# A vision block on eight cores: the front rebuilt around weight-mixed projections, seven PSUM banks and a plain fp32 gate/up

## The chip, the cores and the metric

The kernel runs on the 8 NeuronCores of one Trainium2 chip, each core on its own 8 of the 64 images, without any exchange between cores. The metric is the device time of the slowest core in microseconds, median over runs. The profiled execution is one run; its rows come from the slowest of its cores, core 6, unless another is named.

## What is computed

Per image, a patch embedding with a class token and positions (37 tokens of 256 channels), one RWKV-like mixing block on the layer-normed tokens, and one gated feed-forward block whose activations and weights are both quantised to FP4 in blocks of 16:

```python
h = concat([cls, patches @ W.T + b]) + pos_enc
u = layernorm(h)
xt = layernorm(u) * ln_w + ln_b                  # eps 1e-5 both times
prev = xt shifted by one token (zero for token 0)
K = (xt*mk + prev*(1-mk)) @ Wk.T                 # V with mv, Wv the same
R = sigmoid((xt*mr + prev*(1-mr)) @ Wr.T)
S_t = S_{t-1} * sigmoid(decay) + K_t             # scan over tokens
h = h + u + (R * (S*exp(first) + K) * V) @ Wo.T
x = layernorm(h)
q = fp4_quant_dequant                            # scale = max|block|/6, grid 0 .5 1 1.5 2 3 4 6
h = h + q(silu(q(x) @ q(w_gate).T) * (q(x) @ q(w_up).T)) @ q(w_down).T
```

## The kernel before

**Tiling.** A core has 296 tokens in three tiles of 111, 111 and 74 tokens (whole images). For the channel-major part (k, v, r, the scan) tile 0 is group 0 (111 columns) and tiles 1 and 2 are group 1 (185 columns).

**Order.** Nothing is scheduled by a tool: each engine has a hand-written list of calls at the end of its block, and executes it strictly in that order; semaphores make it wait. PSUM banks go round among jobs in two lists, `A_ORDER` (embedding, turned z, r, k, v, output product) over banks 5, 6 and 7, and `B_ORDER` (turned weights, gate/up, down) over banks 0 to 3. Bank 4 holds block maxima.

**Quantisation.** Each FP4 unit u runs through steps on several engines, always in this order: `block_max`, `block_scale`, `block_inverse`, `scaled` (VectorE), `magnitude` (ScalarE, line 529), `magic` (VectorE, 734), then round (317), back (323) and the multiply with the scale (`dequant`, 329), each on VectorE or GpSimd as the lists say. Units 0 to 3 are gate/up weights (three of 768 elements per partition, unit 3 with 512), 4 and 5 the down weights (704 each), 6 to 8 the FFN inputs of the three tiles, 9 to 17 pieces of the hidden activations. `round_fused` and `back_fused` are VectorE's own form.

**Front.** SP's queue loads gate/up part 0, half the embedding weight, patches 0, the other half, `pos_enc` and `pos_add`, part 1, patches 1 and 2, parts 2 and 3, the mixing weights, the down weights. TensorE runs a burst of products on the identity (`warm`, 8 of them; each plain fp32 product is two records in the trace), embeds a tile in six products, and adds the positions by a product with the identity (line 1049), for which GpSimd first adds `pos` and `pos_b` (356). Statistics on VectorE (769 to 782), small steps on GpSimd (`ln1_small`, line 335), then on ScalarE `norm` (461), `residual` (469) and, after a turn on TensorE, `affine` (479).

**k, v, r.** r is weight-mixed: `scale_weights` (483) multiplies the columns of Wr with mr and 1 - mr, and `project` (1059) adds own and previous tokens by products with both. k and v are token-mixed: ScalarE's `own_part` (492) writes xt times mk, VectorE's `mix` (785, line 793) adds the previous token's part, and four products with the unscaled weight follow (1084). Then on VectorE `scan`, `sum_and_key`, `times_value`, `times_receptance` (798 to 831), and on TensorE the output product `mix_out` (1088), whose statistics (838 to 849), GpSimd's `ln3_small` (335) and ScalarE's `x_norm` (515) give the FFN input of a tile.

**Gate and up.** The weights are turned on TensorE (1180) and kept as two fp32r tensors: the high part (573), and the rest that a product with the negative identity (1192) leaves in the bank (581). The inputs are split in the same way (1106, 1118, 536, 545). `gate_up` (1123, line 1138) then takes three fp32r products per 128 channels: high x high, high x low, low x high.

## Time and profile before

| | us |
|---|---|
| median of 3 runs (79.47 to 80.31) | 79.73 |
| the profiled execution | 79.76 |
| its span, core 6; all cores 76.2 to 77.7 | 77.7 |
| PE busy, VectorE busy | 62.9, 59.0 |
| ScalarE busy, GpSimd busy | 44.0, 45.8 |

A span runs from a core's first to its last instruction; some 2 us lie around it in the device time. The page has the busy time of each engine, its line of 40 slices (1.94 us each, busy tenths) and groups of instructions by source line. The other views used are instructions in order of time, windows, and the chain of waits that ended last. PE stands for TensorE, DVE for VectorE, ACT for ScalarE, POOL for GpSimd.

### The profile page before, as it was taken

How to read it: one execution, taken by the hardware profiler on the slowest of the kernel's cores; microseconds unless marked ns; L12 is line 12 of the kernel's file. 1: busy time of each engine (PE TensorE's matmuls, PEld its weight loads, DVE VectorE, ACT ScalarE, POOL GpSimd, SP SyncE). 2: the span in 40 equal slices, each digit the busy share in tenths (PEclk: the TensorE clock that was granted, in tenths of full speed). 3: DMA queues.
4: the chain of work that ended last, by engine and by line, in shares of the span. 5: the costliest groups of instructions: out<-in, count | busy, mean ns of one | idle time of the engine just before them, and what ended most of it. 6: DMA issues, size and time to landing. Idle time of an engine off the chain costs nothing. (4 is left out here: it accounts for less than half of the span.)

```text
span 77.7 us, 1174 instructions; the slowest of 8 cores (76.2 to 77.7 us)
## 1 busy us (share of the span) xinstructions
PE 62.9 (81%) x332; PEld 50.4 (65%) x332; DVE 59.0 (76%) x158; ACT 44.0 (57%) x128; POOL 45.8 (59%) x82
## 2 busy tenths in 40 slices
PE   0990399999994925899987399799999999999930
PEld 0980377788693914898887297678878578555510
DVE  0085604199999999999999979679999999996020
ACT  4999000019969690485992897996865654333200
POOL 6100049562899998076358699922858998984000
PEclk9999999999999999759999999999999999999996
DMA  0969999998100000000000000000000000020201
GB/s 11 292 153 245 273 318 326 361 315 297 75 0 0 13 0 0 0 8 0 0 0 0 0 0 0 0 0 8 0 0 0 0 0 0 0 59 0 59 0 39
DMA packets 2405, 5.54 MB, mean 71 GB/s; under 512 B 440, under 2 KB 1120, under 8 KB 2272
## 3 DMA queue, kind: packets, MB, share of 16 engines
q1 hardware_dynamic: 2256, 5.47, 23.8%
q8 instruction: 2, 0.03, 0.2%
q10 hardware_dynamic: 144, 0.01, 0.1%
q14 instruction: 3, 0.02, 0.1%
HBM read 5.18 MB, written 0.30 MB: 71 GB/s over the span
## 5 line engine op out<-in xcount | busy, mean ns | idle before, releaser
L1045 PE MATMUL bank<-w_t,patch_t 128*111 128x256 f32 (+1 forms) x36 | 11.0, 468 | 3.2 <-DMA patch_t<-in_patches 3.2
L1138 PE MATMUL bank<-gu_t,x_dqt 128*111 128x512 f32 (+3 forms) x54 | 12.8, 383 | 0.0
L1045 PEld LDWEIGHTS bank<-w_t,patch_t 128*111 128x111 f32 (+1 forms) x36 | 7.5, 212 | 5.9 <-DMA patch_t<-in_patches 3.5
L1138 PEld LDWEIGHTS bank<-gu_t,x_dqt 128*111 128x111 f32 (+1 forms) x54 | 8.4, 164 | 2.3
L1168 PE MATMUL bank<-dn_t,h_dqt 128*111 128x256 f32 (+3 forms) x36 | 9.1, 386 | 0.0
L707 DVE TENSOR_REDUCE bank<-gu_nat 128x48 f32<-128x768 f32 (+1 forms) x4 | 3.5, 890 | 7.0 <-DMA gu_nat<-in_w_gate_up 7.0
L529 ACT ACTIVATE q_abs<-gu_nat 128x768 bf16<-128x768 f32 (+1 forms) x4 | 3.2, 794 | 9.8 <-DVE gu_nat L726 9.8
L1084 PE MATMUL bank<-mixed,att_t 128*128 128x111 f32 (+1 forms) x32 | 5.6, 323 | 3.0 <-DVE mixed L793 2.0
L734 DVE TENSOR_SCALAR q_abs<-q_abs 111x256 bf16<-111x256 bf16 (+5 forms) x15 | 6.9, 459 | 1.2 <-ACT q_abs L529 0.9
L1030 PE MATMUL bank<-ident 128*128 128x128 f32 x30 | 5.7, 360 | 2.0 <-POOL cst L344 2.0
L1084 PEld LDWEIGHTS bank<-mixed,att_t 128*128 128x128 f32 x32 | 4.9, 205 | 3.4 <-issue 3.3
L793 DVE SCALAR_TENSOR_TENSOR mixed<-xt,one_minus,mixed 128x108 f32<-128x108 f32 (+1 forms) x8 | 6.7, 882 | 0.0
L1168 PEld LDWEIGHTS bank<-dn_t,h_dqt 128*111 128x111 f32 (+3 forms) x36 | 5.3, 164 | 2.1 <-issue 1.1
L1030 PEld LDWEIGHTS bank<-ident 128*128 128x128 f32 x30 | 5.2, 266 | 2.0 <-POOL cst L344 2.0
L329 POOL TENSOR_TENSOR hid<-hid,q_scale 111x256 f32<-111x256 f32 (+3 forms) x9 | 5.5, 620 | 1.7 <-DVE hid L753 1.0
L329 POOL TENSOR_TENSOR gu_nat<-gu_nat,q_scale 128x768 f32<-128x768 f32 (+1 forms) x4 | 5.5, 1385 | 1.0 <-DVE gu_nat L323 0.9
L356 POOL TENSOR_TENSOR pos<-pos,pos_b 128x256 f32<-128x256 f32 x1 | 0.7, 722 | 8.5 <-DMA pos_b<-in_pos_add 8.5
L529 ACT ACTIVATE q_abs<-hid 111x256 bf16<-111x256 f32 (+3 forms) x9 | 3.5, 398 | 3.8 <-DVE hid L726 3.8
L720 DVE RECIPROCAL bank<-q_scale 111x16 f32<-111x16 f32 (+6 forms) x18 | 5.4, 306 | 0.2
L317 POOL TENSOR_TENSOR gu_nat<-gu_nat,q_abs 128x768 f32<-128x768 f32 (+1 forms) x3 | 4.4, 1480 | 1.8 <-DVE q_abs L734 1.8
L317 POOL TENSOR_TENSOR dn_nat<-dn_nat,q_abs 128x704 f32<-128x704 f32 x2 | 3.3, 1638 | 3.3 <-DVE q_abs L734 3.3
L317 POOL TENSOR_TENSOR hid<-hid,q_abs 111x256 f32<-111x256 f32 (+2 forms) x7 | 4.8, 696 | 0.5 <-DVE q_abs L734 0.2
(107 smaller groups left out, 160.4 us busy)
## 6 DMA issues: line engine op xcount, KB each, us to landing
gu_nat<-in_w_gate_up SPq DMA_DIRECT2D x3, 384.0 KB, 8.4
att_t<-in_w_mix SPq DMA_DIRECT2D x1, 1024.0 KB, 11.6
w_t<-in_w_embed SPq DMA_DIRECT2D x2, 384.0 KB, 6.8
dn_nat<-in_w_down SPq DMA_DIRECT2D x1, 704.0 KB, 12.6
patch_t<-in_patches SPq DMA_DIRECT2D x2, 333.0 KB, 7.9
gu_nat<-in_w_gate_up SPq DMA_DIRECT2D x1, 256.0 KB, 9.2
...
```

The source lines that it names most:

```text
L317: engine.tensor_tensor(v, v, q_abs[u][0:n, :], ALU.add).then_inc(s_q[u], 1)
L329: engine.tensor_tensor(blocks(v), blocks(v), q_scale[u][0:n, :].unsqueeze(2).broadcast_to([n, nb, BLK]), ALU.mult).then_inc(s_q[u], 1)
L529: nc.scalar.activation(q_abs[u][0:n, :], value[u], ACT.Abs, scale=MAGIC).then_inc(s_q[u], 1)
L707: nc.vector.tensor_reduce(q_max[u][0:n, :], blocks(value[u]), AX.X, ALU.max, apply_absolute_value=True).then_inc(s_q[u], 1)
L720: nc.vector.reciprocal(q_inv[u][0:n, :], q_scale[u][0:n, :]).then_inc(s_q[u], 1)
L734: nc.vector.tensor_scalar(q_abs[u][0:n, :], q_abs[u][0:n, :], 1.5 * MAGIC, None, ALU.max).then_inc(s_q[u], 1)
L793: nc.vector.scalar_tensor_tensor(own, prev, one_minus[:, m, k:k + 1], own, ALU.mult, ALU.add).then_inc(s_mixed, 1)
L1030: nc.tensor.matmul(banks[bank][:, 0:P], ident[:, :], ident[:, :], start=True, stop=True)
L1045: nc.tensor.matmul(ps[0:n, 0:C], patch_t[:, at:at + n], w_t[:, c, :], start=(c == 0), stop=False)
L1084: last = nc.tensor.matmul(ps[:, d * w:(d + 1) * w], att_t[:, m, k, d * P:(d + 1) * P], mixed[:, m, k, lo:hi], start=(k == 0), stop=(k == K ...
L1138: last = nc.tensor.matmul(ps[0:n, 0:2 * cn], x_dqt[a][:, j, k, 0:n], gu_t[w][:, k, 2 * c0:2 * (c0 + cn)], start=(k == a == w == 0), stop=( ...
L1168: last = nc.tensor.matmul(ps[0:n, 0:C], h_dqt[0:rows, j, c, 0:n], dn_t[0:rows, c, :], start=(c == 0), stop=(c == IC - 1))
```

## The change

- **Burst.** `WARM` goes from 8 to 22 products. The other two places with `keep_busy` go.
- **Positions.** One tensor of 74 rows (37 of `pos_enc`, 37 of class token and bias) is loaded instead of two of 128 rows. GpSimd makes a 74 x 111 selection matrix with a memset and four selects, and a product with it adds both rows of each token.
- **k, v, r.** All three are weight-mixed. `own_part` and `mix` go; `scale_weights` runs for k, v and r; the order is k, v, r in group 0 and k, v, r in group 1.
- **Banks.** Each of seven banks has its own list of jobs.
- **Gate and up.** The split in high and low goes with all its products and copies; one plain fp32 product per 128 channels is left.
- **Loads.** Patches 1 ahead of part 1, the mixing weights ahead of part 3.
- **Silu table.** Loaded ahead of the first magnitude.
- **Lists.** The order on all four engines is new in the front. On GpSimd, `ln1_small` moves ahead of the multiply of the unit before it, and `ln3_small(0)` ahead of units 3, 4 and 5.

```diff
-WARM = 8
+WARM = 22
+BANK_JOBS = {
+    0: [("wt", 0, 0), ("wt", 1, 0), ("wt", 2, 0), ("wt", 3, 0), ("xt", 0), ("xt", 1), ("xt", 2), ("ht", 0, 1),
+        ("ht", 1, 1), ("ht", 2, 2)],
+    1: [("wt", 0, 1), ("wt", 1, 1), ("wt", 2, 1), ("wt", 3, 1), ("gu", 0, 1), ("gu", 1, 1), ("gu", 2, 2)],
+    2: [("em", 0), ("k", 0), ("wo", 0), ("gu", 0, 0), ("gu", 1, 0), ("gu", 2, 1), ("dn", 2)],
+    3: [("em", 1), ("v", 0), ("wo", 1), ("gu", 0, 2), ("gu", 1, 2), ("dn", 0)],
+    5: [("em", 2), ("zt", 2), ("v", 1), ("dt", 1), ("dt", 2), ("ht", 0, 0), ("ht", 1, 0), ("ht", 2, 0)],
+    6: [("zt", 0), ("zt", 1), ("k", 1), ("dt", 3), ("dt", 0), ("ht", 0, 2), ("ht", 1, 2), ("ht", 2, 1)],
+    7: [("r", 0), ("r", 1), ("wo", 2), ("gu", 2, 0), ("dn", 1)],
+}
...
@@ SP
             load_positions()
+            load_patches(1)
             load_part(1)
-            load_patches(1)
             load_patches(2)
             load_part(2)
+            load_mixing()
             load_part(3)
-            load_mixing()
             load_down()
...
@@ GpSimd
-            def positions():
-                pool.wait_ge(s_par, 32)
-                nc.gpsimd.tensor_tensor(pos[:, :], pos[:, :], pos_b[:, :], ALU.add).then_inc(s_pos, 1)
+            def selection():
+                nc.gpsimd.memset(select[:, :], 0.0).then_inc(s_select, 1)
+                for n, image in enumerate(SELECT_IMAGES):
+                    pool.wait_ge(s_select, n + 1)
+                    nc.gpsimd.affine_select(out=select[:, :], in_=select[:, :], compare_op=ALU.not_equal, fill=1.0,
+                                            base=image * T, pattern=[[-1, TI * T]],
+                                            channel_multiplier=1).then_inc(s_select, 1)
...
             constants()
-            positions()
+            selection()
             back_by_m(0)
+            ln1_small(0)
             dequant(0)
-            ln1_small(0)
+            ln1_small(1)
             round_by_m(1)
-            ln1_small(1)
+            ln1_small(2)
             dequant(1)
-            ln1_small(2)
             round_by_m(2)
             back_by_m(2)
             dequant(2)
+            ln3_small(0)
+            round_by_m(3)
+            round_by_m(4)
+            dequant(3)
+            back_by_m(4)
+            dequant(4)
             round_by_m(5)
-            round_by_m(3)
+            ln3_small(1)
             dequant(5)
-            dequant(3)
-            ln3_small(0)
-            round_by_m(4)
-            back_by_m(4)
-            ln3_small(1)
-            dequant(4)
             ln3_small(2)
             dequant(7)
...
@@ ScalarE, the new list
+            load_vectors(); decay_tables(); first_factors(); silu_table()
+            magnitude(0); norm(0); residual(0); magnitude(1); affine(0); norm(1); residual(1)
+            weights_out(0, 0); weights_out(0, 1); scale_weights(0); magnitude(2); scale_weights(1)
+            norm(2); residual(2); affine(1); scale_weights(2); affine(2); magnitude(3); receptance(0)
+            weights_out(1, 0); weights_out(1, 1); magnitude(4); x_norm(0); keep_residual(0)
+            magnitude(5); magnitude(6); weights_out(2, 0); weights_out(2, 1); receptance(1)
+            weights_out(3, 0); weights_out(3, 1); x_out(0); x_norm(1); keep_residual(1)
...
@@ VectorE, the new list from round_by_m(0)
+            round_by_m(0); embed_stats(0); embed_mean(0); embed_variances(0)
+            block_max(1); block_scale(1); block_inverse(1); scaled(1); block_max(2)
+            embed_stats(1); embed_mean(1); embed_variances(1); magic(1)
+            block_scale(2); block_inverse(2); scaled(2); embed_stats(2); embed_mean(2); embed_variances(2)
+            block_max(3); block_scale(3); block_inverse(3); back_by_m(1)
+            scan(0); scaled(3); sum_and_key(0); magic(2); times_value(0)
+            block_max(4); block_scale(4); block_inverse(4); magic(3); times_receptance(0); scaled(4)
+            block_max(5); block_scale(5); block_inverse(5)
+            mixing_stats(0); mixing_mean(0); mixing_variance(0); scan(1); scaled(5); magic(4)
+            block_max(6); block_scale(6); block_inverse(6); scaled(6); sum_and_key(1); back_by_m(3)
+            round_fused(6); back_fused(6); dequant(6); times_value(1); magic(5); times_receptance(1)
+            back_by_m(5); mixing_stats(1); mixing_mean(1); mixing_variance(1); mixing_stats(2); block_max(7)
...
@@ TensorE
-                    for a, w in ((0, 0), (0, 1), (1, 0)):
-                        last = nc.tensor.matmul(ps[0:n, 0:2 * cn], x_dqt[a][:, j, k, 0:n],
-                                                gu_t[w][:, k, 2 * c0:2 * (c0 + cn)],
-                                                start=(k == a == w == 0), stop=((k, a) == (KC - 1, 1)))
+                    last = nc.tensor.matmul(ps[0:n, 0:2 * cn], x_dqt[:, j, k, 0:n], gu_t[:, k, 2 * c0:2 * (c0 + cn)],
+                                            start=(k == 0), stop=(k == KC - 1))
...
@@ TensorE, the new list
+            warm(); embed(0); embed(1); turn_z(0); turn_weights(0); embed(2); turn_z(1)
+            project(0, 'k'); project(0, 'v'); turn_z(2); project(0, 'r'); turn_weights(1)
+            project(1, 'k'); mix_out(0); project(1, 'v'); turn_weights(2); project(1, 'r'); turn_weights(3)
+            turn_x(0); mix_out(1); mix_out(2); gate_up(0, 0); gate_up(0, 1); turn_x(1); gate_up(0, 2)
+            turn_down(1); turn_down(3); turn_down(2); turn_down(0); gate_up(1, 0)
...
```

The new lists of ScalarE, VectorE and TensorE are set here several calls to a line; in the kernel each has its own.

## Rows read from the trace of the kernel before

**Rows 1.** The page: span, busy time by engine, VectorE's slices, the mixing instructions.
```profile
span 77.7 us, 1174 instructions; the slowest of 8 cores (76.2 to 77.7 us)
PE 62.9 (81%) x332; PEld 50.4 (65%) x332; DVE 59.0 (76%) x158; ACT 44.0 (57%) x128; POOL 45.8 (59%) x82
DVE  0085604199999999999999979679999999996020
L793 DVE SCALAR_TENSOR_TENSOR mixed<-xt,one_minus,mixed 128x108 f32<-128x108 f32 (+1 forms) x8 | 6.7, 882 | 0.0
```

**Rows 2.** VectorE in order of time: start, us, line, operation, [idle before].
```profile
15.17 0.43 DVE L769 BATCH_NORM_STATS2 stats<-bank 111x6 f32<-111x256 f32 x1 [2.24 <-PE bank L1049]
...
26.86 2.64 DVE L793 SCALAR_TENSOR_TENSOR mixed<-xt,one_minus,mixed 128x108 f32<-128x108 f32 x2
...
36.62 0.71 DVE L793 SCALAR_TENSOR_TENSOR mixed<-xt,one_minus,mixed 128x180 f32<-128x180 f32 x2
...
40.43 0.42 DVE L838 BATCH_NORM_STATS2 stats<-bank 111x6 f32<-111x256 f32 x1
...
48.84 0.43 DVE L707 TENSOR_REDUCE bank<-u 111x16 f32<-111x256 f32 x1 [0.34 <-ACT u L515]
```

**Rows 3.** Windows: busy by engine, PEclk (granted clock), DMA share, GB/s.
```profile
28.00:32.00 4.00, 1.70 (x13) 1.58 (x14) 4.00 (x5) 1.01 (x4) 2.87 (x2) 0.99 0.00 0
32.00:36.00 4.00, 4.00 (x18) 4.00 (x18) 3.96 (x9) 3.46 (x7) 2.22 (x2) 0.58 0.01 4
...
40.00:44.00 4.00, 2.33 (x16) 2.17 (x16) 3.87 (x12) 2.28 (x10) 2.42 (x5) 1.00 0.00 0
```

**Rows 4.** TensorE in order of time: the burst and the first tile's embedding.
```profile
2.00 3.78 PE L1030 MATMUL bank<-ident 128*128 128x128 f32 x16 [2.00 <-POOL cst L344]
8.96 5.46 PE L1045 MATMUL bank<-w_t,patch_t 128*111 128x256 f32 x12 [3.18 <-DMA patch_t<-in_patches]
```

**Rows 5.** TensorE of core 5 in order of time, the same embedding.
```profile
8.41 1.55 PE L1045 MATMUL bank<-w_t,patch_t 128*111 128x256 f32 x6 [2.62 <-DMA patch_t<-in_patches]
10.44 1.55 PE L1045 MATMUL bank<-w_t,patch_t 128*111 128x256 f32 x6 [0.48 <-DMA w_t<-in_w_embed]
```

**Rows 6.** ScalarE in order of time: first weight scaling, and what follows the fourth.
```profile
19.82 0.54 ACT L489 ACTIVATE own_w<-att_t,vec 128x256 f32<-128x256 f32 x1
...
21.42 0.86 ACT L529 ACTIVATE q_abs<-gu_nat 128x768 bf16<-128x768 f32 x1
```

**Rows 7.** TensorE in order of time: r of group 0, the first output product.
```profile
25.33 0.37 PE L1072 MATMUL bank<-xt,own_w 128*128 128x111 f32 x2
...
27.10 0.51 PE L1056 MATMUL bank<-ident,z 111*128 111x111 f32 x4
...
36.76 1.12 PE L1095 MATMUL bank<-att_t,rkv 128*111 128x256 f32 x4
37.71 0.60 PE L1099 MATMUL bank<-hu,ident 111*111 111x256 f32 x2
```

**Rows 8.** The chain of waits that ended last, from GpSimd rounding unit 4 on.
```profile
43.58 1.77 POOL dn_nat L317
45.35 0.07 issue
45.41 1.54 POOL dn_nat L323
46.95 0.86 POOL ln L335 x2
...
48.24 0.56 ACT u L515
```

**Rows 9.** GpSimd in order of time: rounding of unit 3.
```profile
35.30 1.16 POOL L317 TENSOR_TENSOR gu_nat<-gu_nat,q_abs 128x512 f32<-128x512 f32 x1 [0.23 <-DVE q_abs L734]
```

**Rows 10.** In order of time: a gate/up group, the last two, and VectorE's last reading.
```profile
55.44 1.62 PE L1138 MATMUL bank<-gu_t,x_dqt 128*111 128x512 f32 x6
...
61.55 2.65 PE L1138 MATMUL bank<-gu_t,x_dqt 128*74 128x512 f32 x12
...
67.00 0.34 DVE L856 TENSOR_TENSOR hid<-bank,silu 74x192 f32<-74x192 f32 x1
```

293 lines of the change are left out of this document (88 added, 205 removed), and 5 rows, old and new, of the table B_ORDER.

## Prediction

> **What bounds the kernel now.** I read the page first. VectorE is busy 59.0 of 77.7 us, and its line of slices is nearly full from slice 8 to slice 36 (about 16 to 72 us) with one thin place in the middle [rows 1]. PE's busy share is larger, but it moves little when PE waits, so I went on to VectorE's instructions in order of time. There the reader is to see four marks: the first statistics at 15.17, the token mixing (`mix`, line 793) at 26.86, the statistics of the first output product at 40.43, and the first maximum of the second FFN input (unit 7) at 48.84 [rows 2]. From 48.84 to the end the kernel is a fixed tail of 77.7 - 48.84 = 28.9 us in which VectorE hardly waits. So a change in the front is worth what it does to that last mark, plus what it does to the tail itself. The windows then show where TensorE falls to half clock: busy 1.70 us of 28 to 32, then a granted clock of 0.58 from 32 to 36 [rows 3], though 40 to 44, with 2.33 us busy, stays at 1.00.
>
> **Embedding.** Before, core 6 runs its 12 records of the first tile from 8.96 in 5.46 us, at 1.2 GHz, after a burst of 16 records that began at 2.00 and took 3.78 (0.236 each) [rows 4]. Core 5 ran the same records at 2.4 GHz, 6 in 1.55 us, and then had to wait for the second half of the weight until 10.44 [rows 5]. That is the floor: 10.44 + 1.28 (six starts 0.213 apart) + 0.66 for the position product = 12.4. The new burst has 44 records from 2.00. With the clock up for the last 28 of them (half of 0.236 each) it ends at 9.1; with only the last 14, at 10.7, and then the statistics start at 10.7 + 2.56 + 0.66 = 13.9. I take 12.9 for the slowest core, nearer the DMA floor, as the tile itself needs no burst to have ended before 9.3: 2.3 us won against 15.17, bounds 1.3 and 2.8. The selection costs GpSimd a memset and four selects of some 0.3 us at 2 to 4 us, while it waits for nothing else; one transfer of 76 KB stands for two of 128 KB, so patches 1 land ahead of 12.4. The early silu table puts its load ahead of the first magnitude, where VectorE's idle time until 12.9 covers it (it stood idle for 2.24 us ahead of 15.17), and takes the load out of the middle of ScalarE's work.
>
> **VectorE.** Eight `mix` instructions go, 6.7 us in all [rows 1]; the dearest two took 2.64, the cheapest two 0.71 [rows 2]. Nothing is added to VectorE. So the limit of the gain is 2.3 + 6.7 = 9 us less the block maximum of part 1 (0.9), which now stands behind the statistics. Whether any of it is kept depends on what VectorE then waits for.
>
> The dear pair ran while GpSimd was busy, the cheap pair while it was not. The Trainium skill (SBUF — State Buffer, "Who interferes with whom") says that a VectorE instruction with two SBUF inputs and a GpSimd instruction that reads SBUF shut each other out. By that rule some 4 of the 6.7 us are waits for GpSimd that the next such instruction may inherit, and the limit would be 4 rather than 8 us. The sum below goes by waits in queue order and does not need either.
>
> **ScalarE in the front.** With E for the start of the first statistics (12.9), VectorE does statistics and variance (1.1), then unit 1 up to its scaling (0.96 + 0.2 + 0.5 + 0.95), the next maximum (0.9), the second statistics and variance (1.1); GpSimd's small steps add 1.0. ScalarE's second `norm` can start at E + 6.6. Behind it stand, each start to start: residual 0.45, weights out 0.9, four scalings of the k weights 1.6 (19.82 to 21.42, [rows 6]), magnitude 0.75, v weights 1.6, norm, residual and affine 1.6, r weights 1.6, the last affine 0.75. Eight more scalings than before, 2 x 1.6 = 3.2 us, and all in one line: k can begin at E + 10.2 = 23.1, v at 25.5, r at E + 15.6 = 28.6. A projection in this form over 111 columns takes 27.10 - 25.33 = 1.77; over 185 columns it is between that and 1.77 x 185 / 111 = 2.95, and I take 2.6, as part of each record's time does not grow with its columns; the output product takes 36.76 to 38.31, 1.55 [rows 7]. In queue order: r to 30.3, weights turned 0.7, k of group 1 2.6, output product 1.55: it is full at T = 35.1 with a warm TensorE. It was 38.31 before, and read only at 40.43, so 5.3 us seem won.
>
> TensorE stands still from 20.6 to 23.1 and again for 0.7 and 1.3 us before 28.6, more than the 2 us that came ahead of the fall before [rows 3]. Products at 1.2 GHz cost double: v, r and part of k, less the time in which r's weights are not ready anyway: 0 to 2.3 us, I take 1.0. T = 36.1.
>
> **GpSimd behind the first output product.** This is where I expect the loss. `ln3_small(0)` now stands in GpSimd's queue ahead of the rounding of units 3, 4 and 5, where before units 3 and 5 were done ahead of it. GpSimd has finished unit 2 near 31.9 and stands still, some 3 to 4 us, until T + 0.7, though unit 3 has long been ready. Then comes, in one line: small steps to T + 1.9; round 3, 1.16; round 4, 1.76, which first waits for its magic step (0.4); a wait of 1.0 for VectorE's `back_by_m(3)`; scale 3, 1.1 (by the 1.16 of a like size); back 4, 1.54; scale 4, 1.5, by the same; round 5, 1.6 [rows 8, 9]. That is T + 12.1. VectorE's `back_by_m(5)` (0.9) waits for it, and behind that stand the statistics of output product 1 (1.0), then GpSimd's small steps and ScalarE's `x_norm` (46.95 to 48.80 before, 1.85 with a gap in it, 1.4 without [rows 8]). Unit 7's maximum starts at T + 15.4, where before it came 48.84 - 40.43 = 8.4 after the statistics. If the rounding found its data earlier and the locks cost nothing it is T + 15.0.
>
> Between turning the weights and output product 1 (its `rkv` comes at T + 10.6, held behind `magic(5)`), TensorE has about 0.7 us of work in 4.7. If it falls to 1.2 GHz again, output products 1 and 2 take 2.9 and 2.6 us, and the mark moves by up to 1.05; I take 0.5. So the mark is 36.1 + 15.4 + 0.5 = 52.0, against 48.84: 3.2 later.
>
> **Gate and up.** Six fp32r products of 512 columns took 55.44 to 56.89, 0.24 each [rows 10]. No row shows a plain fp32 one of that width. From below it is the same 0.24; from above, two records of 256 columns started 0.213 apart [rows 5], so a 512-column product is 4 x 0.213 = 0.85. I take the upper, as it is the same kind of operand. A group goes from 1.44 to 1.71, the narrow ones (three of nine) by a little less: 2.2 us more in all, less 0.7 at most for the products of the inputs' low part. TensorE ended its groups at 64.2 and VectorE read the last at 67.0 [rows 10], and it now starts the first at about T + 13.5 = 49.6, ahead of VectorE's mark and not behind it, so the 1.5 us lie in that slack of 2.8; without it they would stand in the sum. The 18 copies and 18 products of the weights' low part were beside VectorE's work: nothing.
>
> **Sum.** 52.0 + 28.9 = 80.9 us of span. The profiled execution took 79.76 us with a span of 77.7, so 2.06 lie around it; the median of the runs is 79.73, the same. **83.0 us**, 4% slower. The change does most of what its words say in the front, and gives it back behind GpSimd.
>
> **Rivals.**
> 1. TensorE stays at 2.4 GHz wherever I have it fall: 1.5 us less, 81.5. For it: 40 to 44 in [rows 3]. Chance 0.20; my forecast 0.45.
> 2. The clock stays low through r, k and both output products, and the burst runs past the patches: 13.9 + 22.2 + 2.3 + 15.4 + 1.05 + 28.9 + 2.06 = 85.8. Chance 0.10.
> 3. No change, 79.7: VectorE does not wait for round 5, because GpSimd's line behind T takes 12.3 instead of 15.4 (the locks fall the other way and `back_by_m(3)` is early). Chance 0.12. The freed 6.7 us then just pay for the waits.
> 4. Faster. One mechanism: ScalarE's line between E + 6.6 and E + 16.2 is 4 to 5 us shorter, so that T comes at 31.2, when GpSimd reaches its small steps. Then nothing stands still; the mark is 31.2 + 15.4 = 46.6, TensorE's dearer groups take back up to 1.5, and the time is 77.6 to 79.1. It decides from T under 33.4. Against it: the scalings are measured, and their order is fixed. Chance 0.13.
>
> One rule of the Trainium skill would make it worse: ScalarE: Activation LUTs ("Table sets: the hidden batching unit") lists tanh beside exp and beside sigmoid, and has a table load at each change of set. No row here has a tanh behind a silu load. Were it reloaded, the load before `receptance(0)` would stand in front of an output product that waits until 33.5 anyway, and the one before the first gate would lie in TensorE's lead: the same 83.0.
>
> **How the numbers follow.** My own case has 81.3 to 85 from its bounds (front 12.4 or 13.9, clock 0 or 3.3). The range over the cases is 79.5 to 85.5, leaving out most of rival 4 and the end of rival 2. About 1% is what a measurement of this kernel tells from no change. Faster 0.13, same 0.12, slower 0.75.
>
> **What would show it.** First statistics by 13.9 at the latest; k's product near 23, r's near 29; output product 0 full at 35 to 37; GpSimd without work for about 3 us before `ln3_small(0)`; VectorE idle before `back_by_m(5)` with GpSimd's `dn_nat` as the releaser; unit 7's maximum near 52; nine gate/up groups of 1.7 and 1.3 us. I am wrong if VectorE has no idle time of a microsecond between 35 and 50, or if the mark comes before 48.8.

## The result, and the profile after

The changed kernel takes 84.31 us (84.29 to 85.23, 4 runs), the kernel before 79.83 (79.47 to 80.31, 4 runs) beside it: ratio 1.0585, 95% interval 1.0494 to 1.0677. Slower, as forecast; 83.0 was 1.3 too low. The profiled execution is the slowest of the four, 85.23 us with a span of 83.3 on core 1, so 1.9 us lie around the span, nearly as before. The other three executions have spans of 82.5, so the rows below hold about 0.9 us more than the median does. Here and below, medians and ranges take in executions that fell into a slower state (up to 88.6 us), the ratios leave them out.

The page of the changed kernel: span, busy times, VectorE's slices, the granted clock, the gate/up group.

```profile
span 83.3 us, 1141 instructions; the slowest of 8 cores (81.8 to 83.3 us)
PE 69.9 (84%) x336; PEld 50.9 (61%) x336; DVE 54.4 (65%) x150; ACT 38.8 (47%) x105; POOL 45.2 (54%) x83
DVE  0092626999902679679999361889939998986120
PEclk9999999999855599999999555899999999999999
L1039 PE MATMUL bank<-gu_t,x_dqt 128*111 128x512 f32 (+3 forms) x36 | 15.7, 573 | 0.0
```

Where VectorE's line of slices was nearly full from 16 us on [rows 1], it now has three holes, and the granted clock has two stretches at half. VectorE in order of time gives the holes a place and a releaser; the rows answer to the four marks of [rows 2]:

```profile
12.08 0.43 DVE L709 BATCH_NORM_STATS2 stats<-bank 111x6 f32<-111x256 f32 x1 [1.75 <-PE bank L974]
...
26.55 0.62 DVE L732 TENSOR_TENSOR_SCAN s_sb<-decay_t,bank 128x222 f32<-128x222 f32 x1 [3.54 <-PE bank L1000]
...
35.94 0.43 DVE L767 BATCH_NORM_STATS2 stats<-bank 111x6 f32<-111x256 f32 x1 [1.22 <-PE bank L1014]
...
43.10 1.64 DVE L312 TENSOR_TENSOR u<-u,q_scale 111x256 f32<-111x256 f32 x1
...
46.10 0.53 DVE L760 SCALAR_TENSOR_TENSOR rkv<-r_sb,skv_sb 128x370 f32<-128x370 f32 x1
48.04 0.89 DVE L306 TENSOR_TENSOR dn_nat<-q_abs,dn_nat 128x704 f32<-128x704 bf16 x1 [1.41 <-POOL dn_nat L300]
49.62 0.43 DVE L767 BATCH_NORM_STATS2 stats<-bank 111x6 f32<-111x256 f32 x1 [0.69 <-PE bank L1014]
...
52.18 0.43 DVE L767 BATCH_NORM_STATS2 stats<-bank 74x6 f32<-74x256 f32 x1 [1.72 <-PE bank L1014]
52.53 0.41 DVE L647 TENSOR_REDUCE bank<-u 111x16 f32<-111x256 f32 x1
```

The first statistics came 3.1 us sooner (12.08 for 15.17) and those of output product 0 by 4.5 (35.94 for 40.43); unit 7's maximum is 3.7 us late (52.53 for 48.84). So between the two, where VectorE needed 8.4 us before, it now needs 16.6, and 8.2 us are lost there. GpSimd in order of time shows what stands ahead of `back_by_m(5)` (48.04):

```profile
36.67 0.19 POOL L318 TENSOR_TENSOR ln<-mv,cst 111x1 f32<-111x1 f32 x1 [2.91 <-DVE mv L773]
...
37.64 1.16 POOL L300 TENSOR_TENSOR gu_nat<-gu_nat,q_abs 128x512 f32<-128x512 f32 x1
...
41.62 1.17 POOL L312 TENSOR_TENSOR gu_nat<-gu_nat,q_scale 128x512 f32<-128x512 f32 x1 [1.01 <-DVE gu_nat L306]
42.75 1.71 POOL L306 TENSOR_TENSOR dn_nat<-q_abs,dn_nat 128x704 f32<-128x704 bf16 x1
...
46.26 1.75 POOL L300 TENSOR_TENSOR dn_nat<-dn_nat,q_abs 128x704 f32<-128x704 f32 x1 [0.28 <-DVE q_abs L674]
```

It stood idle for 2.91 us, waiting for output product 0, while unit 3, ready since 32.1, stood in its list behind the small steps. From then on it had one line of work up to 48.01, with waits of 1.01 and twice 0.28 us in it. TensorE in order of time, from the second output product to the first gate/up group of tile 1, and two windows (columns as in [rows 3]):

```profile
46.69 2.04 PE L1010 MATMUL bank<-att_t,rkv 128*111 128x256 f32 x4 [1.49 <-DVE rkv L760]
...
49.38 1.91 PE L1010 MATMUL bank<-att_t,rkv 128*74 128x256 f32 x4
...
51.94 4.05 PE L1039 MATMUL bank<-gu_t,x_dqt 128*111 128x512 f32 x8
56.34 0.41 PE L1021 MATMUL bank<-ident,u 111*128 111x111 f32 x2 [0.35 <-POOL u L312]
56.65 1.51 PE L1039 MATMUL bank<-gu_t,x_dqt 128*111 128x384 f32 x4
58.00 0.82 PE L1092 MATMUL bank<-ident,dn_nat 128*128 128x128 f32 x6
59.47 0.88 PE L1092 MATMUL bank<-ident,dn_nat 128*128 128x128 f32 x6 [0.65 <-ACT dn_t L551]
60.19 1.88 PE L1039 MATMUL bank<-gu_t,x_dqt 128*111 128x512 f32 x4
```

```profile
24.00:28.00 4.00, 4.00 (x20) 4.00 (x20) 1.45 (x4) 4.00 (x11) 0.59 (x1) 0.50 0.01 2
...
48.00:52.00 4.00, 4.00 (x11) 2.48 (x10) 1.66 (x5) 0.56 (x1) 1.57 (x5) 0.50 0.00 0
```

Four products of output product 1 take 2.04 us at 1.2 GHz, where they took 1.12 at 2.4 [rows 7]. VectorE's idle 0.69 and 1.72 us ahead of the two statistics are where it shows. What the mark pays can be worked out from the rows: 0.69 us directly, and 0.55 more because unit 7's maximum stands behind the second of these statistics, though its input was ready at 51.98 (an estimate of 1.2 us in all). Ahead of the first stretch at 1.2 GHz TensorE had stood idle for 2.51 us; ahead of the second for 1.33, 1.30 and 1.49, with 0.66 and 0.41 us of products between.

### The profile page after: what moved, and what is told of

Same layout as the page of the kernel before. It is cut to its first block, busy times and chain, and to the rows that moved or that the text cites. A ratio compares the mean times of both kernels' runs of the same rounds, so it can differ in the third digit from the quotient of the medians.

```text
span 83.3 us, 1141 instructions; the slowest of 8 cores (81.8 to 83.3 us)
## 1 busy us (share of the span) xinstructions
PE 69.9 (84%) x336; PEld 50.9 (61%) x336; DVE 54.4 (65%) x150; ACT 38.8 (47%) x105; POOL 45.2 (54%) x83
## 4 chain that ended last, share of the span: by engine, by line
PE 49%; DVE 19%; DMA 12%; ACT 6%; issue 5%; SPq 3%; POOL 2%; DVEq 0%
PE bank L1039 13%; DMA gu_nat<-in_w_gate_up 12%; PE bank L1068 10%; PE bank L998 6%; PE bank L1010 6%; PE bank L996 4%; DVE bank L647 3%; PE bank L1000 3%; PE bank L1014 3%; PE bank L1050 2%; DVE q_abs L674 2%; DVE u L693 2%; ACT gu_t L539 1%; DVE bank L660 1%; POOL ln L318 1%
## 5 line engine op out<-in xcount | busy, mean ns | idle before, releaser
L1039 PE MATMUL bank<-gu_t,x_dqt 128*111 128x512 f32 (+3 forms) x36 | 15.7, 573 | 0.0
L998 PE MATMUL bank<-xt,prev_w 128*128 128x108 f32 (+1 forms) x48 | 9.9, 338 | 0.0
L1039 PEld LDWEIGHTS bank<-gu_t,x_dqt 128*111 128x111 f32 (+1 forms) x36 | 5.9, 173 | 6.2 <-issue 5.2
L998 PEld LDWEIGHTS bank<-xt,prev_w 128*128 128x128 f32 x48 | 8.7, 235 | 0.0
L970 PE MATMUL bank<-w_t,patch_t 128*111 128x256 f32 (+1 forms) x36 | 8.4, 384 | 0.3 <-DMA patch_t<-in_patches 0.3
L996 PE MATMUL bank<-xt,own_w 128*128 128x111 f32 (+1 forms) x24 | 6.3, 353 | 2.5 <-ACT prev_w L474 2.5
L970 PEld LDWEIGHTS bank<-w_t,patch_t 128*111 128x111 f32 (+1 forms) x36 | 5.8, 165 | 2.3 <-DMA patch_t<-in_patches 0.8
L306 POOL TENSOR_TENSOR gu_nat<-q_abs,gu_nat 128x768 f32<-128x768 bf16 x2 | 3.3, 1654 | 6.6 <-DVE gu_nat L300 6.5
L996 PEld LDWEIGHTS bank<-xt,own_w 128*128 128x128 f32 x24 | 4.8, 236 | 2.8 <-ACT prev_w L474 2.7
L1010 PE MATMUL bank<-att_t,rkv 128*111 128x256 f32 (+1 forms) x12 | 5.0, 560 | 1.5 <-DVE rkv L760 1.5
L1000 PE MATMUL bank<-xt,own_w 128*128 128x111 f32 (+1 forms) x24 | 5.9, 335 | 0.0
```

What stands on the lines that cost most here:

```text
L970: nc.tensor.matmul(ps[0:n, 0:C], patch_t[:, at:at + n], w_t[:, c, :], start=(c == 0), stop=False)
L996: nc.tensor.matmul(sum_d, own_w[:, m, 0, cols], xt[:, 0, lo:hi], start=True, stop=False)
L998: nc.tensor.matmul(images(sum_d)[:, :, 1:T], prev_w[:, m, k, cols], images(xt[:, k, lo:hi])[:, :, 0:T - 1], start=False, stop=False)
L1000: last = nc.tensor.matmul(sum_d, own_w[:, m, 1, cols], xt[:, 1, lo:hi], start=False, stop=True)
L1010: nc.tensor.matmul(ps[0:n, 0:C], rkv[g][:, k, at:at + n], att_t[:, 3, k, :], start=(k == 0), stop=False)
L1039: last = nc.tensor.matmul(ps[0:n, 0:2 * cn], x_dqt[:, j, k, 0:n], gu_t[:, k, 2 * c0:2 * (c0 + cn)], start=(k == 0), stop=(k == KC - 1))
```

## The experiments

They went in four groups, each with its own runs of the kernel before (79.70 to 80.12 us). Two marks are compared in all: unit 7's maximum, as in the prediction, and the first gate/up group of tile 1 on TensorE, which the runs showed to be the better one (table at the end of this section). Rows are those of the slowest core; where the other seven tell something else, it is said.

**1. GpSimd's order alone.**

```diff
 GpSimd:   dequant(2)
-          ln3_small(0); round_by_m(3); round_by_m(4); dequant(3)
+          round_by_m(3); dequant(3); ln3_small(0); round_by_m(4)
 VectorE:  block_inverse(5)
+          back_by_m(3)
           mixing_stats(0) ... sum_and_key(1)
-          back_by_m(3)
```

> The changed kernel, with two moves: GpSimd rounds and scales unit 3 ahead of ln3_small(0), and VectorE does back_by_m(3) in its idle 1.2 us ahead of mixing_stats(0). If the loss sits in GpSimd's line behind output product 0 (round 3 and scale 3 stand in it with 1.2 + 1.0 wait + 1.2 us, and its locks hold VectorE's unit 6 for 2.7 us), rkv of group 1 comes 2 to 3 us earlier than 46.1 and the time falls from 84.3 by 2 to 2.5. If TensorE's dearer gate/up groups bound the tail by themselves, the start of the groups moves by the same but no more; if the clock alone decides, it falls by under 1.

Measured: 83.38 us, ratio to before 1.0413 (1.0331 to 1.0494, from two executions), 0.9 less than the changed kernel by the medians, 1.4 by the ratios. `rkv` of group 1 came at 43.87 instead of 46.10, and unit 7's maximum at 49.01 instead of 52.53, so the queue held the mark back (some of the 3.5 us is clock: on this core output products 1 and 2 ran at 2.4 GHz). But only 2.0 us of it reached tile 1's first group. TensorE in order of time:

```profile
47.15 3.60 PE L1039 MATMUL bank<-gu_t,x_dqt 128*111 128x512 f32 x8
52.83 0.58 PE L1021 MATMUL bank<-ident,u 111*128 111x111 f32 x2 [2.08 <-POOL u L312]
53.20 2.81 PE L1039 MATMUL bank<-gu_t,x_dqt 128*111 128x384 f32 x4
```

TensorE is early, waits 2.08 us in order for the turned input of tile 1, and then its clock falls (0.50 from 54 to 56 us): the next group takes 2.81 us where the same shape takes 1.51 in the changed kernel. The other seven cores of this execution do none of this. Their output products ran in part or wholly at 1.2 GHz, TensorE waited 0.3 to 1.2 us, the group took 1.51, and tile 1's first group came at 56.59 to 57.70, earlier than the 58.19 of the core with the warm output products. On them what the mark gained is in the span: in the median of the eight cores the mark is 2.1 us earlier than in the changed kernel and the span 2.0 shorter.

**2. The clock alone.** Products on the identity, whose result nobody reads, fill TensorE's gaps.

```diff
+          keep_busy(9, "k", 0)
           project(0, 'k')
+          keep_busy(2, "v", 0)
           project(0, 'v'); turn_z(2)
+          keep_busy(4, "r", 0)
           project(0, 'r') ... project(1, 'r')
+          keep_busy(3, "wo", 2)
           turn_weights(3)
+          keep_busy(5, "wo", 2)
           turn_x(0)
+          keep_busy(6, "wo", 2)
           mix_out(1)
```

> The changed kernel with products on the identity in TensorE's gaps (9, 2 and 4 ahead of k, v and r of group 0; 3, 5 and 6 ahead of weights 3, x 0 and output product 1), into banks that are free then. If the clock costs what its rows say, k and v take 1.8 instead of 3.4 us, output product 0 is full 1 us earlier, output products 1 and 2 take 1.5 and 1.3 instead of 2.9 and 2.5, the first gate/up group 1.9 instead of some 2.5: the time falls by 2.5 to 3.5. If queue order holds everything else, it falls by under 1.

Measured: 84.25 us, ratio 1.0535 (1.0455 to 1.0615, from two executions): nothing won, though k, v and the output products all ran at 2.4 GHz and unit 7's maximum came at 50.13. Here too TensorE waited 2.09 us for tile 1's input, at 53.95, and the group behind it took 2.87. All eight cores had this wait (2.08 to 2.10 us), but only five lost the clock behind it. TensorE of core 4 and, below it, of core 6:

```profile
53.44 0.41 PE L1021 MATMUL bank<-ident,u 111*128 111x111 f32 x2 [2.10 <-POOL u L312]
53.76 2.69 PE L1039 MATMUL bank<-gu_t,x_dqt 128*111 128x384 f32 x4
...
53.55 0.41 PE L1021 MATMUL bank<-ident,u 111*128 111x111 f32 x2 [2.09 <-POOL u L312]
53.87 1.51 PE L1039 MATMUL bank<-gu_t,x_dqt 128*111 128x384 f32 x4
```

Unit 7's maximum stood at 49.61 on core 4 and at 49.73 on core 6. Tile 1's first group came at 58.81 and 57.41, and the spans are 81.9 and 80.5. The wait alone costs nothing behind the mark (core 6 has the 7.7 us from the maximum to the group of the changed kernel); the clock that falls behind it costs 1.4 us, and the end moves by the same 1.4. On the slowest cores clock and queue each bring the mark forward by 2.4 to 3.5 us, and either gain ends in this fall.

**3. Plain fp32 gate/up in the kernel before**, the split and all its copies and products taken out.

```diff
-                    for a, w in ((0, 0), (0, 1), (1, 0)):
-                        last = nc.tensor.matmul(ps[0:n, 0:2 * cn], x_dqt[a][:, j, k, 0:n], gu_t[w][...], ...)
+                    last = nc.tensor.matmul(ps[0:n, 0:2 * cn], x_dqt[:, j, k, 0:n], gu_t[...], ...)
```

> The kernel before, with the plain fp32 gate/up alone: no low parts of weights and inputs, no copies of them, one product per 128 channels. My prediction had its dearer groups in a slack of 2.8 us: by it no change, 79.5 to 80.2. If TensorE bounds the tail, nine groups at 0.2 to 0.27 more each come out at the end: 81 to 82. If the removed ScalarE copies counted, faster than 79.5.

Measured: 81.30 us, 1.5 more than the 79.79 beside it. Only two executions can be set beside it, 80.91 and 81.30, so the cost is 1.1 to 1.5 us, without an interval. It is what the second theory said (TensorE bounds the tail, 81 to 82), and not the slack of the prediction. Unit 7's maximum stayed (49.05 for 48.84 on the slowest cores, 48.1 for 48.2 in the median of the eight); the groups begin at 50.52, behind it, and end at 66.3 instead of 64.2.

**4. k and v weight-mixed in the kernel before**: `scale_weights(0)` and `(1)` in the places of `own_part(0, 0)` and `(0, 1)`, `mix` gone.

```diff
-WEIGHT_MIXED = "r"
+WEIGHT_MIXED = "kvr"
-            own_part(0, 0)
+            scale_weights(0)
-            own_part(0, 1)
+            scale_weights(1)
-            mix(0, 0); mix(0, 1); mix(1, 0); mix(1, 1)
```

> The kernel before, with k and v weight-mixed as r already is, alone: mix and own_part go, scale_weights(0) and (1) stand where own_part(0, 0) and (0, 1) stood; every other list as it was. If the 6.7 us of mixing are VectorE's own time and its order of before keeps it supplied, unit 7's maximum comes 3 to 5 us earlier than 48.8 and the time is 75 to 77. If what goes are mostly waits for GpSimd that the next instructions inherit, or ScalarE's 3.2 us more hold k and v, 79 to 80.

Measured: 79.86 us, ratio 0.9990 (0.9956 to 1.0025): no difference. VectorE in order of time shows where its 6.7 us went; the last line is TensorE's start of k of group 0:

```profile
31.49 0.62 DVE L801 TENSOR_TENSOR_SCAN s_sb<-decay_t,bank 128x222 f32<-128x222 f32 x1 [4.36 <-PE bank L1070]
...
40.29 0.93 DVE L801 TENSOR_TENSOR_SCAN s_sb<-decay_t,bank 128x370 f32<-128x370 f32 x1 [2.05 <-PE bank L1070]
...
43.10 0.54 DVE L821 SCALAR_TENSOR_TENSOR skv_sb<-sk_sb,bank 128x370 f32<-128x370 f32 x1 [0.94 <-PE bank L1070]
...
28.13 0.45 PE L1066 MATMUL bank<-xt,own_w 128*128 128x111 f32 x2 [1.32 <-ACT r_sb L507]
```

4.36 + 2.05 + 0.94 = 7.35 us of waiting for k and v stand in place of 6.7 us of mixing. The work was taken off VectorE and the same time came back as a wait for TensorE's larger projections. k of group 0 starts 1.5 us sooner than before (28.13 for 29.61), behind `receptance(0)`, which stands on ScalarE behind the new scalings. But it takes 3.3 us, with a granted clock of 0.57 from 28 to 32, where the products with the unscaled weight took 1.11; k of group 1 takes 2.5 at full clock where it took 1.4.

**5. TensorE's order on top of 1.** The third group of tile 0 and two of the turned down weights fill the wait for tile 1.

```diff
           gate_up(0, 1)
-          turn_x(1); gate_up(0, 2); turn_down(1); turn_down(3)
+          gate_up(0, 2); turn_down(1); turn_down(3); turn_x(1)
 ScalarE:  keep_residual(2)
-          magnitude(8); gate(0, 1); x_out(1); gate(0, 2); magnitude(9)
+          gate(0, 1); gate(0, 2); magnitude(8); x_out(1); magnitude(9)
           down_out(1); down_out(3)
```

> The changed kernel with the queue order of a_queue, and on TensorE the third gate/up group of tile 0 and two of the turned down weights moved ahead of the turned input of tile 1; on ScalarE the silu of that group moved ahead of the tile's magnitude, and the tile's copy in front of the copies of the down weights. Theory A (TensorE's line is what sets the tail): the wait of 2.08 us in a_queue for the turned input, with the cold group of 2.81 behind it, disappears, because 1.5 us of gate/up and 1.1 us of turned weights lie in it. The first group of tile 1 comes at 55.5 instead of 58.19, the silu waits of VectorE (1.47 and 1.86) fall to under 1 together, and the time is 83.4 - 2.5 = 80.9. Rival B (VectorE and GpSimd set the tail, and TensorE's wait is only what is left over): the turned input still comes at 52.8, and the tail does not move: 83.4, at the best 82.8.

Measured: 83.93 us, ratio 1.0555 (1.0504 to 1.0606): neither theory. The wait for the turned input is gone, but another stands two instructions further on. TensorE in order of time:

```profile
55.38 0.82 PE L1092 MATMUL bank<-ident,dn_nat 128*128 128x128 f32 x6
56.04 0.35 PE L1021 MATMUL bank<-ident,u 111*128 111x111 f32 x2
58.36 0.89 PE L1092 MATMUL bank<-ident,dn_nat 128*128 128x128 f32 x6 [1.97 <-ACT dn_t L551]
```

The turned down weights had moved forward on TensorE, while ScalarE's copies, which free their banks, stayed behind `magnitude(9)`, a step that needs VectorE. Also, output products 1 and 2 ran mostly at 1.2 GHz on this core (0.68 and 0.50 from 46 to 50 us) and at 2.4 on the slowest core of experiment 1, behind nearly equal gaps (2.12 and 0.75 us here, 2.14 and 0.74 there).

**6. The same with the split put back.**

```diff
 on a_queue_pe:
+ gate_up in three fp32r products; negative_identity, x_rest, weights_rest, leave_x_rest, leave_rest
+ leave_rest(2, 0); leave_rest(2, 1)          ahead of project(1, 'r')
  mix_out(1) ahead of turn_x(0); ScalarE: down_out(1) ahead of magnitude(9)
```

> The kernel a_queue_pe with the split in a high and a low part put back for gate and up: three fp32r products per 128 channels in place of one plain fp32 one, the negative identity, and the copies and products of the low parts, placed in ScalarE's and TensorE's idle stretches. Theory A (with the wait gone TensorE's dearer groups are all that is left against the kernel before): a group takes 1.44 instead of 1.7, and the time falls by the 1.5 us that b_plain cost, from 80.9 to 79.4, so equal to the kernel before within 1%. Rival B (VectorE has become the bound of the tail in a_queue_pe): the split takes nothing off, 80.9. Rival C: the copies of the low parts on ScalarE (18 of some 0.5 us) delay receptance and the output products in this list, which has less room than the list of before: over 82.

Measured: 83.63 us, ratio 1.0460 (1.0399 to 1.0521). Rival C: ahead of r of group 1 TensorE waited 2.0 us for ScalarE's copy of part 2, and VectorE then waited 2.08 us for that projection's `receptance(1)` ahead of `rkv`. In the median of the cores unit 7's maximum came 1.9 us later than in experiment 5, and the rest behind it got 2.2 us shorter. Two orders were changed beside the split, so the run settles nothing about it alone; experiment 12 is nearer to that.

**7. The burst alone, in the kernel before.**

```diff
-WARM = 8
+WARM = 22
```

> The kernel before with one number changed: 22 products in the burst instead of 8. Theory A (VectorE is full from the first statistics on, so that each microsecond at the start is kept): the embedding of the first tile runs at full clock, the first statistics start at 12.5 instead of 15.17, unit 7's maximum comes 2 us earlier, at 46.8, and the time is 77.7. Rival B (VectorE's work behind the first statistics is held by ScalarE, GpSimd or the patches of the second tile): the first statistics are early, but a new wait takes it up ahead of 36, and the time is within 0.5% of 79.8. Rival C (between both): half is kept, 78.8.

Measured: 79.06 us, ratio 0.9928 (0.9893 to 0.9964): 0.7 us faster, between rival B (79.4 at the least) and rival C (78.8). In the profiled execution the first tile was embedded at full clock, but VectorE's mark did not move. VectorE in order of time:

```profile
13.94 0.96 DVE L707 TENSOR_REDUCE bank<-gu_nat 128x48 f32<-128x768 f32 x1 [4.45 <-DMA gu_nat<-in_w_gate_up]
...
17.24 1.55 DVE L707 TENSOR_REDUCE bank<-gu_nat 128x48 f32<-128x768 f32 x2 [0.42 <-DMA gu_nat<-in_w_gate_up]
```

Before, the block maximum of part 2 is read at 17.11, with no wait of note from there to 48.84. The same holds on every core: in the kernel before and in experiments 7, 8 and 10, 32 cores in all, unit 7's maximum comes 31.7 to 31.9 us behind VectorE's reading of part 2. An earlier embedding finds VectorE waiting for part 1 or 2 of the gate/up weights: in the median of the cores that reading stands at 16.3 with the longer burst and at 16.4 without, though the embedding of the first tile now takes at most 3.2 us on a core instead of up to 5.5. Where the 0.7 us of the median comes from, the profile (79.92 us, one of the longer executions) doesn't show.

**8. The burst, the load order and the early silu table, in the kernel before.**

```diff
+            load_patches(1)
             load_part(1)
-            load_patches(1)
+            silu_table()            ahead of magnitude(0)
-            silu_table()            behind weights_out(1, 0)
```

> The kernel b_burst with two more parts of the front: patches 1 loaded ahead of part 1 of the gate/up weights, and the silu table loaded ahead of the first magnitude instead of before the copies of the low parts. Theory A: the patches of the second tile came too late for the earlier start, so this gains on b_burst by 0.3 to 1 us, and the table load of 1.28 us at 37.7 on ScalarE leaves a line that VectorE did not wait for: nothing for it. 77.3. Rival B: part 1 comes later behind the patches, and VectorE waits for it at its block maximum: up to 0.5 us slower than b_burst. Rival C: with silu's table loaded first, ScalarE has to load the table of tanh or exp again: at least one load of 1.28 us ahead of the second receptance, 0 to 1 us.

Measured: 79.78 us, ratio 1.0015 (0.9988 to 1.0042): rival B, and a little dearer. Part 1 was read at 14.38 instead of 13.94 (in the median of the cores 13.6 instead of 12.6), still ahead of the statistics in VectorE's order, and unit 7's maximum came at 48.89. The 0.7 us of the burst are given back. Rival C's second table load did not come: this kernel has four, as the one before, the last of them silu's at 7.00.

**9. All mends of the order together.** Experiments 1 and 2, TensorE's order of 5, and ScalarE's copies mended:

```diff
 ScalarE, on 1, 2 and 5:
-          magnitude(8); x_out(1); magnitude(9); down_out(1); down_out(3)
+          magnitude(8); down_out(1); x_out(1); down_out(3); magnitude(9)
```

> The changed kernel with every order mend at once: GpSimd's and VectorE's order of a_queue; the products on the identity of a_fill in front of k, v, the turned weights and output product 1; the TensorE order of a_queue_pe; and on ScalarE the two copies of turned down weights that a_queue_pe waited 1.97 us for (one ahead of the turned input, both ahead of the magnitude of unit 9). Theory A (a chain of in-order waits, each with a stretch at half clock behind it, and a TensorE-bound tail): with all of them gone only gate/up's dearer groups are left. First group at 47, first of tile 1 at 54 to 55 instead of 58.19, VectorE's silu waits under 1 us together; the time is 81.3, the 1.5 us of b_plain over the kernel before. Rival B (TensorE's time between the first gate/up group and the end is full as it stands, or VectorE has its own waits for GpSimd there): 83 or more, no better than a_queue.

Measured: 80.71 us (80.43 to 81.32, 10 runs), ratio 1.0086 (1.0053 to 1.0118). That is 3.6 us under the changed kernel, and theory A's time with 0.6 us to spare, though its marks came later than it said (first group 48.91 for 47, tile 1's 56.48 for 54 to 55). TensorE in order of time:

```profile
48.91 4.89 PE L1039 MATMUL bank<-gu_t,x_dqt 128*111 128x512 f32 x12
53.64 0.82 PE L1092 MATMUL bank<-ident,dn_nat 128*128 128x128 f32 x6
54.29 0.35 PE L1021 MATMUL bank<-ident,u 111*128 111x111 f32 x2
55.51 1.13 PE L1092 MATMUL bank<-ident,dn_nat 128*128 128x128 f32 x6 [0.86 <-ACT dn_t L551]
```

Tile 1's first group starts at 56.48 instead of 60.19. Apart, the mends brought 0.9 (order) and 0.1 (clock), and TensorE's order on top of the first brought nothing. The fourth, ScalarE's copies, was not run without the others, so how much of the 3.6 us is its own is not shown.

**10. Burst, selected positions, and the statistics first, in the kernel before.**

```diff
+ WARM = 22; selection() and one tensor of 74 rows in place of positions()
-            block_max(1); embed_stats(0); block_scale(1); embed_mean(0); block_inverse(1); embed_variances(0)
+            embed_stats(0); embed_mean(0); embed_variances(0); block_max(1); block_scale(1); block_inverse(1)
```

> The kernel before with three parts: 22 products in the burst, positions by selection (one tensor of 76 KB in place of two of 128 KB, no addition on GpSimd), and the statistics of tile 0 ahead of the block maximum of part 1 on VectorE. In the kernel before and in b_burst VectorE reads part 2 of the gate/up weights at 17.1 to 17.3 and has no wait of more than 0.4 us between there and unit 7's maximum at 48.84 and 49.05. Theory A (the load of the parts sets that mark): 180 KB less ahead of part 1 at some 270 GB/s brings parts 1 and 2 in 0.6 us sooner, so block maximum of part 2 comes at 16.6, unit 7's maximum at 48.3, and the time is 79.1, or 78.5 with what the burst has brought. Rival B (the locks between VectorE and GpSimd shift with the order): between 79.0 and 80.5, no different from the kernel before.

Measured: median 79.80 beside 80.12 for the kernel before, ratio 0.9920 (0.9876 to 0.9964). Part 1 was read at 14.35 behind the statistics (13.43), part 2 at 16.95, and unit 7's maximum came at 48.67, 0.2 sooner. The selection is worth no more than the burst alone can give.

**11. Experiment 9 without the products on the identity.**

> The kernel a_mended without the products on the identity in front of k, v, the turned weights and output product 1: the order mends alone. Theory A (each wait of TensorE of 2 us or more has a stretch at half clock behind it, and those stretches are a loss of their own): k, v and, on most cores, output products 1 and 2 run at 1.2 GHz again, the first gate/up group starts 1.5 to 3 us later than 48.9, and the time is 82.0 to 83.0, between a_mended (80.71) and a_queue (83.38). Rival B (the order is all that matters and the clock is made good elsewhere, as in a_fill, which gained 0.1): within 0.5 us of a_mended, 80.4 to 81.2.

Measured: 86.89 us (86.09 to 87.02, 4 runs), outside both theories. From 56 us to the end the granted clock of all eight cores was neither 1.2 nor 2.4 GHz but 0.81 of full speed, and the mean granted clocks of all four executions are low (0.88 to 0.91), so the time can't be set against those of the other kernels. Up to 55 us it can be read: k, v and output products 1 and 2 ran mostly at 1.2 GHz, and the first gate/up group started at 50.63 instead of 48.91. Two windows of this kernel:

```profile
48.00:52.00 4.00, 4.00 (x12) 2.17 (x11) 2.44 (x12) 0.95 (x2) 2.44 (x6) 0.73 0.00 0
...
60.00:64.00 4.00, 4.00 (x13) 1.94 (x12) 2.80 (x10) 2.09 (x7) 2.60 (x5) 0.81 0.00 0
```

So the fill is worth 1.7 us at the first gate/up group (1.4 in the median of the cores, where theory A had 1.5 to 3); what it is worth in the time stays open.

**12. Experiment 9 with the split put back**, `leave_rest(2, ...)` behind r of group 1. The fill has 26 products here instead of 29, set between the new ones.

> The kernel a_mended with the split of gate and up put back: fp32r products in three parts per 128 channels, negative identity, copies and products of the low parts. Those of part 2 stand behind r of group 1 and its receptance, which is where a_queue_pe_split had a wait of 2.02 us ahead of it. Theory A (TensorE's dearer groups are what is left between a_mended and the kernel before): 1.0 to 1.5 us less, 79.2 to 79.7, at or just under the kernel before. Rival B (in a_mended VectorE's work from unit 7's maximum at 50.35 on sets the end, 29.1 us as in the kernel before, so that cheaper groups take nothing off): 80.4 to 81. Rival C (the low parts' copies on ScalarE, 18 of about 0.5 us, push receptance and the output products): over 81.

Measured: 80.58 us (80.32 to 80.94), ratio 1.0115 (1.0072 to 1.0158). The time is that of rival B, the same as experiment 9, but not its mechanism: cheaper groups do take something off. From tile 1's first group to the end it is 22.1 to 22.4 us on all eight cores, against 23.0 to 23.1 in experiment 9. But unit 7's maximum comes 33.4 us behind the reading of part 2 on every core, against 32.6, so with the split in, 0.8 us are lost ahead of it, and the two cancel.

The profiles whose marks differ, in us from the span's start on the slowest core (experiments 4, 7, 8 and 10 have the maximum at 49.23, 49.05, 48.89 and 48.67 and end 28.8 to 29.0 us later, as the kernel before does). The last column has the medians of the eight cores for the maximum, the first group and the span:

| kernel | unit 7's maximum | first group of tile 1 | span | maximum to group | group to end | median core |
|---|---|---|---|---|---|---|
| before | 48.84 | 55.44 | 77.7 | 6.6 | 22.3 | 48.2, 54.8, 77.1 |
| changed | 52.53 | 60.19 | 83.3 | 7.7 | 23.1 | 51.6, 59.3, 82.4 |
| 1, queue | 49.01 | 58.19 | 81.2 | 9.2 | 23.0 | 49.5, 57.3, 80.4 |
| 2, fill | 50.13 | 59.35 | 82.4 | 9.2 | 23.0 | 50.2, 58.8, 81.9 |
| 3, plain in before | 49.05 | 56.10 | 79.2 | 7.0 | 23.1 | 48.1, 55.2, 78.3 |
| 5, TensorE's order | 51.23 | 59.09 | 82.1 | 7.9 | 23.0 | 49.8, 57.5, 81.3 |
| 6, the same, split | 53.32 | 60.25 | 82.2 | 6.9 | 22.0 | 51.7, 58.6, 80.4 |
| 9, mended | 50.35 | 56.48 | 79.5 | 6.1 | 23.0 | 49.0, 55.2, 78.3 |
| 12, mended, split | 50.08 | 56.33 | 78.7 | 6.2 | 22.4 | 49.9, 56.1, 78.4 |
| 11, fill out | 51.18 | 57.86 | 85.2 | 6.7 | 27.3 (at 0.81) | 49.6, 56.3, 83.6 |

The column "group to end" is the finding: once tile 1's first group has started, the end is 23.0 to 23.2 us away with plain products, whatever VectorE's mark was. That holds on 47 of the 48 cores of the changed kernel and experiments 1, 2, 3, 5 and 9; the one other (24.7, core 2 of experiment 5) lost its clock just behind the mark (2.96 us for the group instead of 1.88). With the split it is 22.1 to 22.4 in experiment 12 and on 39 of the 40 cores of the kernel before and experiments 4, 7, 8 and 10 (22.7 on the other), and 21.7 to 22.0 in experiment 6, so with the split it is less fixed. Where the queue mends moved the mark of the slowest core by 3.5 us, this one moved by 2.0.

## Why the prediction was right, and where it missed

**The front.** First statistics 12.9 predicted, 12.08 measured; k's product 23.1 and 22.76; r's 28.6 and 29.49; output product 0 full at 36.1 and 35.9. ScalarE's line of scalings and a clock that falls over k and v were the right terms, and the sum was right within 0.2 us, in part by luck: counted from the first statistics, output product 0 took 23.8 us instead of 23.2, and the statistics were 0.8 us early. Rival 4 was tied to this line being shorter; it was not. Nor did the earlier statistics bring forward what follows on VectorE: it reads part 2 at 16.3 in the median of the cores, as before (16.4). Experiment 4 shows the other half in the kernel before: weight mixing frees VectorE for nothing, as it then waits that long for k and v.

**GpSimd.** Idle ahead of `ln3_small(0)` for 2.91 us (3 to 4 predicted); its line ends at 48.01 (T + 12.1 = 48.2); VectorE waits for `dn_nat` ahead of `back_by_m(5)`. Experiment 1 confirms the order as a cause at the mark, but does not take this wait away: it is 1.41 us there too. `rkv` of group 1 came at 46.10 (T + 10.6 = 46.7). The locks of which the prediction spoke (one of VectorE and GpSimd waiting while the other reads SBUF) are in the rows too: VectorE's `dequant(6)`, 111 x 256, takes 1.64 us from 43.10, ending at 44.74, while GpSimd's `back_by_m(4)` runs from 42.75 to 44.46; the same instruction took 0.42 before. The Trainium skill (SBUF — State Buffer, "Who interferes with whom") says that an instruction of VectorE with two SBUF inputs and an instruction of GpSimd that reads SBUF contend; the trace agrees, with 1.64 us for 0.42.

**The clock.** Output products 1 and 2 ran at 1.2 GHz. The prediction gave this 0.5 of a possible 1.05 us at the mark; by the estimate above it was 1.2, which is more than the whole of the difference (the mark came at 52.53 for 52.0). Rival 1, a TensorE at 2.4 GHz throughout, fell with the windows above.

**The step that missed** is "unit 7's maximum plus a fixed tail of 28.9", with gate/up's 1.5 us in "that slack of 2.8". The tail measured 83.3 - 52.53 = 30.8, 1.9 more. The table splits it in two.

- 0.85 us lie behind tile 1's first group: 23.1 instead of 22.3. The 2.8 us between TensorE's last group and VectorE's reading of it were taken for the slack of all groups. The lines below, ScalarE's silu of tile 1's first group and VectorE's reading of it, before and then in the changed kernel, and last the silu of the last group before, show that they are the slack of the last group alone.
- 1.06 us lie ahead of it: 7.66 from the maximum instead of 6.60. In the kernel before, `turn_down(1)` and `(3)` stand ahead of the first gate/up group; in the new list all four stand behind `turn_x(1)`, which needs VectorE's and GpSimd's unit 7. They take 0.82 us and a wait of 0.65 for ScalarE's copies. This move is in the diff and was not counted. How much of the 1.06 us it has is not shown apart: with the old order the dearer groups alone give 0.45 here (experiment 3), and with order, copies and fill mended 6.1 us are left of the 7.66 (experiment 9).

```profile
57.09 0.38 ACT L554 ACTIVATE silu<-bank 111x256 f32<-111x256 f32 x1 [0.74 <-PE bank L1138]
57.81 0.42 DVE L856 TENSOR_TENSOR hid<-bank,silu 111x256 f32<-111x256 f32 x1
...
62.11 0.38 ACT L520 ACTIVATE silu<-bank 111x256 f32<-111x256 f32 x1 [1.12 <-PE bank L1039]
62.53 0.42 DVE L785 TENSOR_TENSOR hid<-bank,silu 111x256 f32<-111x256 f32 x1 [1.27 <-ACT silu L520]
...
64.24 0.33 ACT L554 ACTIVATE silu<-bank 74x192 f32<-74x192 f32 x1 [0.41 <-PE bank L1138]
```

Before, the last silu is ready at 64.57 and VectorE comes to it at 67.00 [rows 10], 2.4 us later, because it still has other hidden units to do. But tile 1's first silu is ready at 57.47 and read at 57.81, with 0.34 us to spare, and the readings of tile 0 have at most 0.07. There the dearer groups make VectorE wait at once: its waits for silu behind unit 7's maximum add up to 0.2 us before, 1.2 in experiment 3 and 1.6 in the changed kernel. Experiment 3, where only the split was taken out, has this alone: 1.1 to 1.5 us more in all.

A third error is one of consistency. The prediction let TensorE begin gate/up at 49.6, ahead of VectorE's mark, and so hid the dearer groups; but for the mark itself it had output products 1 and 2 take 2.9 and 2.6 us from 46.7. That is 52.2, and 51.94 was measured. The lead it relied on, 2.4 us ahead of the mark, was 0.6. And its own bounds were summed too narrowly: front 12.4 with clock 0 gives 81.0, front 13.9 with clock 3.3 gives 85.8, not 81.3 and 85.

**Rivals.** The silu table loaded early did not bring a second load: the three table loads in the changed kernel's trace all end by 8.0 us, and `receptance(0)` runs at 31.51 in 0.36 us. The Trainium skill (ScalarE: Activation LUTs, "Table sets: the hidden batching unit") names tanh in the sets of exp and of sigmoid, and has a load at a change of set. Read so that silu's set is another and holds no tanh, a reload was to be expected; the measurement decides against this reading. No change and faster (rivals 3 and 4) would have needed GpSimd's line or ScalarE's to be shorter, and neither was.

**Where the 4.5 us come from.** In the profiles, mark by mark: 3.7 at unit 7's maximum (queue and clock), 1.06 behind it up to tile 1's first group, 0.85 from there to the end; together 5.6, in an execution 0.9 above the median. Taking back the first two brought 3.6 us (experiment 9).

How the mark divides is clearest from the reading of part 2, which stands at nearly the same time in all these kernels. Unit 7's maximum comes behind it by 31.7 us in the kernel before, by 34.6 to 36.3 in the changed one, by 33.8 on all cores of experiment 2 (clock full) and by 32.6 on all cores of experiment 9 (clock full, queues mended). So the clock is worth 0.8 to 2.5 us, differently on each core, and the mended orders 1.2; 0.9 is left. It was not taken back by the split either (experiment 12). Its cause was not tested apart, but all cores of experiment 9 still have a wait for GpSimd, and VectorE's slow instructions beside it:

```profile
42.64 1.49 DVE L693 SCALAR_TENSOR_TENSOR u<-q_abs,u 111x256 f32<-111x256 bf16 x1
...
47.16 0.89 DVE L306 TENSOR_TENSOR dn_nat<-q_abs,dn_nat 128x704 f32<-128x704 bf16 x1 [1.42 <-POOL dn_nat L300]
```

The three two-input steps of unit 6 take 3.4 us together where they took 1.7 before, and the wait of 1.42 us ahead of `back_by_m(5)` is the one that the prediction named. The fastest kernels here are the kernel before with a longer burst (0.9928) and with burst and selected positions (0.9920).
